# A convolution block on one core: rounding x in a POOL-issued DMA, a bias as a Mish argument, and later reads of small products

### What does this kernel compute?

```python
xh = conv1x1(gn(x), w_in, b_in)                     # 128 -> 256 channels
kernels = (relu(mean(xh) @ kg_w1.T + kg_b1) @ kg_w2.T + kg_b2).reshape(b, 256, 3, 3)
y = depthwise_conv3x3(xh, kernels)                  # a kernel for every image and channel
x = x + conv1x1(y * tanh(softplus(y)), w_out, b_out)
x = x + relu(real(ifft(linear(fft(gn(x), axis=1)))))
```

### What does the change do?

Five things change.

- **hi** is no longer written by ACT. POOL issues a DMA from x in HBM into the ring (`high`), and the DMA rounds float32 to float16. The first three are issued ahead of the loops, then `high(n + 3)` in strip n, behind POOL's second `tap_add`. POOL's `cast` (lo) waits for that DMA. It is a second read of x from HBM.
- **The last column's bias** becomes a second, small Mish pass on ACT: columns 0 to 70 with beta, column 71 (4 values wide) with beta_last, a sum over six taps that `bias_out` makes once an image. The matmul L666 goes. In the first half of strip 0 and the second of strip 15 the matmul over 288 columns stays.
- **ACT reads small products later:** `pooled_out` and `layer1_bias` behind the first tap product of the strip, `kernels_out` behind the second.
- **POOL's small work** of strips 12 and 13 and the halves in 14 and 15 go behind the first `tap_add`; `hidden_low` goes to the head of strip 13.
- **The tap matrices:** the third moves from the first half of strip 15 to the second, its halves to the head of the next image's strip 0. There PE waits for the matrix to have been read out of the bank, and does layer 1 and product_out of half 0 between the sixth and seventh tap of conv.

```diff
@@ ScalarE
-                act(spent[:, 0:TAPS], bk[:], ACT.Copy, accum_out=beta[:, i % 2:i % 2 + 1]).then_inc(s_beta, 1)
+                act(spent[:, 0:TAPS], bk[:], ACT.Copy, accum_out=beta[:, i % 2:i % 2 + 1])
+                act(spent[:, TAPS:TAPS + 6].rearrange("p (y x) -> p y x", x=2),
+                    bk[:].rearrange("p (y x) -> p y x", x=3)[:, :, 0:2], ACT.Copy,
+                    accum_out=beta_last[:, i % 2:i % 2 + 1]).then_inc(s_beta, 1)
...
-                act(hi[:, 8 * j:8 * j + 8, :], rows_of(strip(n)), ACT.Copy).then_inc(s_hi, 1)
...
-                act(conv_mish(n, t), conv_out(t), ACT.Mish, bias=beta[:, par:par + 1]).then_inc(s_wa, 1)
+                b0, b1 = beta[:, par:par + 1], beta_last[:, par:par + 1]
+                dst, src = conv_mish(n, t), conv_out(t)
+                if edge_tile(n, t):
+                    act(dst, src, ACT.Mish, bias=b0).then_inc(s_wa, 1)
+                else:
+                    act(dst[:, :, 0:CW - 1], src[:, :, 0:CW - 1], ACT.Mish, bias=b0)
+                    act(dst[:, :, CW - 1:CW], src[:, :, CW - 1:CW], ACT.Mish, bias=b1).then_inc(s_wa, 1)
@@ TensorE
-                    if tap == ORDER[0]:
-                        if s + t == 0:
-                            mm(o, vb[:, i % 2, :], valid[:, 0:4, :], start=False, stop=False)
-                        elif s == STRIPS - 1 and t == 1:
-                            mm(o, vb[:, i % 2, :], valid[:, 2:6, :], start=False, stop=False)
-                        else:
-                            mm(o[:, :, CW - 1:CW], vb[:, i % 2, :], valid[:, 1:5, CW - 1:CW], start=False, stop=False)
+                    if tap == ORDER[0] and edge_tile(n, t):
+                        v0 = 0 if s == 0 else 2
+                        mm(o, vb[:, i % 2, :], valid[:, v0:v0 + 4, :], start=False, stop=False)
...
+                if s == 0:
+                    eng.wait_ge(s_wt, 3 * b + 3)
...
-                conv(n, 0, slice(5, TAPS))
+                first = n % STRIPS == 0
+                conv(n, 0, slice(5, 6 if first else TAPS))
                 if m >= 0:
                     layer1(m, 0)
                 if n >= 1:
                     product_out(n - 1, 0)
+
+                if first:
+                    conv(n, 0, slice(6, TAPS))
@@ VectorE
-                if s == 15 and build:
-                    tap_matrices(b + 1, 2, small_bank(1))
...
-                if s == 14 and build:
-                    tap_matrices(b + 1, 1, small_bank(0))
+                if s >= 14 and build:
+                    tap_matrices(b + 1, s - 13, small_bank(0))
@@ GpSimd
+            def high(n):
+
+                b, s, j = n // STRIPS, n % STRIPS, n % 4
+                if n >= 3:
+                    eng.wait_ge(s_cv, 2 * (n - 3) + 1)
+                if n >= 4:
+                    eng.wait_ge(s_xm, 3 * (n - 4) + 3)
+                    eng.wait_ge(s_lo, n - 3)
+                eng.dma_start(hi[:, 8 * j:8 * j + 8, :].rearrange("p r c -> p (r c)"),
+                              x[b, :, s * SP:(s + 1) * SP]).then_inc(s_hi[j], 16)
...
+            for n in range(3):
+                high(n)
             cast(0)
             cast(1)
...
+                if s == 13 and b < B - 1:
+                    hidden_low(b + 1)
 
                 eng.wait_ge(s_tap, NB * n + 1)
+                if s == 0 and b >= 1:
+                    taps_halves(b, 2)
...
+                if n + 3 < N:
+                    high(n + 3)
```

More of the change, by code:

```diff
@@ L103, in conv_preact_kernel @@
         lb = few(2)
-        beta = few(2)
+        beta, beta_last = few(2), few(2)
         bp = [few(2), few(2)]
@@ L141, in conv_preact_kernel @@
         s_valid = sem("s_valid")
-        s_hi = sem("s_hi")
+        s_hi = [sem(f"s_hi{j}") for j in range(4)]
         s_lo = sem("s_lo")
@@ L223, in conv_out, with edge_tile @@
             return psA[:, t, 0:4 * CW].rearrange("p (r c) -> p r c", c=CW)
+        def edge_tile(n, t):
+            return (n % STRIPS, t) in ((0, 0), (STRIPS - 1, 1))
         def conv_mish(n, t):
@@ L484, in _ @@
             eng.wait_ge(s_zero, 5)
-            cast(0)
-            cast(1)
             stats_group("x", 0, small_bank(0))
@@ L512, in slot @@
                     mish_conv(n - 1, 1)
[L513 to L520, removed]
                 if n >= 2:
@@ L526, in slot @@
                     tap_product(n + 1, 0)
+                if s == 12 and build:
+                    pooled_out(b + 1, small_bank(1))
+                if s == 3 and b >= 1:
+                    layer1_bias(b - 1, small_bank(1))
+                if n + 1 < N:
                     tap_product(n + 1, 1)
+                if s == 13 and build:
+                    kernels_out(b + 1, small_bank(1))
                 mish_conv(n, 0)
@@ L744, in small_0 @@
                 b, s = n // STRIPS, n % STRIPS
-                if 12 <= s and b < B - 1:
+                if 12 <= s < 15 and b < B - 1:
                     eng.wait_ge(s_wa, 2 * n)
@@ L778, in small_1 @@
                 b, s = n // STRIPS, n % STRIPS
-                if b < B - 1 and s in (10, 12, 13, 14):
+                if b < B - 1 and s in (10, 12, 13, 14, 15):
                     eng.wait_ge(s_wa, 2 * n + 1)
@@ L786, in small_1 @@
                         bias_rows(b + 1, small_bank(0))
-                    if s == 14:
-                        spread(b + 1, 1, small_bank(0))
+                    if s >= 14:
+                        spread(b + 1, s - 13, small_bank(0))
                 if b >= 1 and s == 1:
@@ L1096, in fold_1 @@
                 P.tensor_scalar(lpt[:, i % 2, :], lt[:], st["1"]["r"][:, 0:1], None, ALU.mult).then_inc(s_lpt, 1)
+            def high(n):
[7 more added lines that the diff above has]
+                              x[b, :, s * SP:(s + 1) * SP]).then_inc(s_hi[j], 16)
             def cast(n):
                 j = n % 4
-                eng.wait_ge(s_hi, n + 1)
+                eng.wait_ge(s_hi[j], 16 * (n // 4 + 1))
+                if n < STRIPS:
+                    eng.wait_ge(s_first[n], 16)
+                else:
+                    eng.wait_ge(s_xin[n % 4], 16 * (n // 4 - 3))
                 P.tensor_tensor(lo[:, 8 * j:8 * j + 8, :], rows_of(strip(n)), hi[:, 8 * j:8 * j + 8, :],
@@ L1142, in slot @@
                 build = b < B - 1
+                if n + 1 < N:
+                    tap_add(n + 1, 1)
                 if s == 12 and build:
@@ L1147, in slot @@
                 if s in (14, 15) and build:
-                    taps_halves(b + 1, 0 if s == 14 else 2)
-                if n + 1 < N:
-                    tap_add(n + 1, 1)
+                    taps_halves(b + 1, s - 14)
                 if m >= 0:
@@ L1161, in slot @@
                 if s == 12 and build:
-                    hidden_low(b + 1)
                     weights_halves(b + 1)
-                if s == 14 and build:
-                    taps_halves(b + 1, 1)
                 if s == 1 and b >= 1:
```

16 lines of the change are left out of this document (1 added, 15 removed).

### What did one profiled run look like?

One profiled execution on the slowest core, in us unless ns is written; L12 is line 12 of the kernel. 1 busy time (PEld: TensorE's weight loads), 2 busy tenths in 40 slices (PEclk: granted clock), 3 DMA queues, 4 the chain that ended last, 5 costly groups with the idle time before them and its releaser, 6 DMA issues.

```text
span 3895.3 us, 65845 instructions
## 1 busy us (share of the span) xinstructions
PE 3759.3 (97%) x22348; PEld 2259.9 (58%) x22348; DVE 3525.0 (90%) x4778; ACT 3448.4 (89%) x5604; POOL 2632.5 (68%) x2132
## 2 busy tenths in 40 slices
PE   4899999999999999999999999999999999999998
PEld 2555655656555555555556555565655556556554
DVE  5899989899998989989899898998989899899996
ACT  4988999898998989989899998999989999898875
POOL 3456676776767767677777767767677776777763
PEclk8999999999999999999999999999999999999999
DMA  3112333333233333333333332333333233231223
GB/s 139 64 46 85 109 108 110 103 109 114 98 114 103 109 109 105 113 104 109 103 112 111 104 110 102 112 111 103 109 104 113 105 109 111 103 113 71 74 73 124
DMA packets 111292, 401.86 MB, mean 103 GB/s; under 512 B 13232, under 2 KB 14320, under 8 KB 110704
## 3 DMA queue, kind: packets, MB, share of 16 engines
q1 hardware_dynamic: 110960, 397.66, 29.5%
HBM read 263.39 MB, written 134.22 MB: 102 GB/s over the span
## 4 chain that ended last, share of the span: by engine, by line
PE 77%; ACT 7%; POOL 4%; issue 3%; DVE 2%; ACTq 0%; POOLq 0%
PE psA L657 35%; PE psBO L703 19%; PE psL L712 9%; PE psBO L681 2%; PE psBO L683 2%; PE psBO L682 2%; ACT tprod L413 2%; POOL tsum L1110 2%; PE psBO L692 1%; ACT XS L454 1%; PE psBO L694 1%; PE psBO L693 1%; ACT xh L386 1%; PE psA L666 1%; DVE accS L924 1%
## 5 line engine op out<-in xcount | busy, mean ns | idle before, releaser
L657 PE MATMUL psA<-hi,wa 128*128 128x288 f16 (+4 forms) x9792 | 1938.6, 280 | 0.8 <-DVE wtmp L881 0.8
L912 DVE SCALAR_TENSOR_TENSOR accB<-xh,vectors,accB 128x1024 f32<-128x1024 f32 x1280 | 1640.1, 1281 | 0.0
L1110 POOL TENSOR_TENSOR tsum<-tsum,tprod 128x1024 f32<-128x1024 f32 x512 | 1210.6, 2364 | 315.9 <-ACT tprod L413 315.9
L924 DVE SCALAR_TENSOR_TENSOR accS<-side,vectors,accS 128x448 f32<-128x448 f32 x2048 | 1398.6, 683 | 24.1 <-ACT accS L422 14.9
L657 PE MATMUL psA<-lo,wa 128*128 128x288 f16 (+5 forms) x4896 | 1322.0, 280 | 0.0
L657 PEld LDWEIGHTS psA<-hi,wa 128*128 128x128 f16 x9792 | 926.8, 98 | 328.7 <-issue 63.0
L703 PE MATMUL psBO<-wm,woutt 128*128 128x512 f32 x2048 | 963.2, 593 | 3.6 <-DVE X L934 2.1
L1114 POOL TENSOR_TENSOR X<-X,zt 128x512 f32<-128x512 f32 x480 | 612.4, 1276 | 464.3 <-DVE accB L912 394.7
L1102 POOL TENSOR_TENSOR lo<-X,hi 128x1024 f16<-128x1024 f32 x256 | 547.6, 2139 | 359.2 <-ACT hi L371 356.9
L703 PEld LDWEIGHTS psBO<-wm,woutt 128*128 128x128 f32 x2048 | 386.5, 190 | 482.4 <-issue 481.0
L413 ACT ACTIVATE tprod<-xh,vectors 128x1024 f32<-128x1024 f32 x512 | 583.6, 1140 | 31.4 <-POOL tsum L1110 29.4
(11 more groups left out here) (166 smaller groups left out, 3434.6 us busy)
## 6 DMA issues: line engine op xcount, KB each, us to landing
X<-in_x_dram SPq DMA_DIRECT2D x256, 512.0 KB, 3.3
out_dram<-X SPq DMA_DIRECT2D x256, 512.0 KB, 2.6
XS<-in_x_dram SPq DMA_DIRECT2D x240, 512.0 KB, 3.3
X<-in_w_t_dram SPq DMA_DIRECT2D x2, 1152.0 KB, 17.6
w1t<-in_w_t_dram SPq DMA_DIRECT2D x1, 256.0 KB, 2.8
wint<-in_w_in_t_dram SPq DMA_DIRECT2D x1, 128.0 KB, 2.3
woutt<-in_w_out_t_dram SPq DMA_DIRECT2D x1, 128.0 KB, 2.8
wm<-in_cos_m_dram SPq DMA_DIRECT2D x1, 64.0 KB, 4.1
```

The source lines that it names most:

```text
L657: last = mm(o[:, r:r + q, 0:cols], w, src[:, at:at + q, SIDE + dx - 1:SIDE + dx - 1 + cols], start=(tap == ORDER[0] and w is wh and src is ...
L912: V.scalar_tensor_tensor(out=rows_of(accB[:]), in0=xh[:, 8 * j + dy:8 * j + dy + 8, dx:dx + W], scalar=kk[i % 2][:, TAPS + k:TAPS + k + 1] ...
L924: V.scalar_tensor_tensor(out=side_out(), in0=side[:, 8 * j + dy:8 * j + dy + 8, dx:dx + SIDE], scalar=kk[i % 2][:, k:k + 1], in1=side_out( ...
L1110: P.tensor_tensor(tsum[:], tsum[:], tprod[:], ALU.add).then_inc(s_ta, 1)
```

### How fast was the old version?

| what | us |
|---|---|
| median of 3 runs (3896.47 to 3899.86) | 3897.74 |
| the profiled execution | 3897.35 |
| its span | 3895.3 |
| PE busy in it | 3759.3 |
| DVE busy | 3525.0 |
| ACT busy | 3448.4 |
| POOL busy | 2632.5 |

### What happened to the run time?

The kernel now needs 2.5% less time.

The changed kernel takes **3799.25 us** (median of 4 runs, 3798.16 to 3800.3), the kernel before 3898.8 on the same chip: ratio 0.9745, 95% interval 0.9728 to 0.9762. It is 99.5 us faster; the forecast was 3764, a gain of 134. The sign and the largest term came out; a quarter of the gain forecast is missing.

The account below looks back on a forecast made before the run. PE was taken as the bound, 14.18 us an ordinary strip falling to 13.77. Terms 89 + 36 - 4 + 11 - 3 = 129 gave 3768, leaned to 3764 us; range 3735 to 3830.

Parts of the forecast that it names:

- Bias: On PE, removing all 480 bias matmuls saves 0.20 us each where PE is the bound: 89 us.
- the count of 445: Bias matmuls outside the first 19 strips, each taken to save 0.20 us on PE; the other 35 give nothing.
- ACT's later reads: In strips 3, 12 and 13, PE idle behind ACT's waits vanishes: 2.6 us an image, 36 us; bounds 0 to 49.
- hi by DMA: POOL's DMA issue is hidden in its wait for DVE's first tap and lands in time: cost 0 in the loop.
- The limit: Longest time from hi's DMA issue to landing that still lets lo be done for product_b: 6.5 us.
- The landing: hi's DMA takes 4.6 us from issue to landing: SP's 3.3 plus one hold-up of 1.28.
- Matrices: Re-timed tap matrices, strips 15 and 0: PE loses 0.3 us an image, 4 us in all; bounds 0 and 15.
- Image 0 and the start: Image 0 gains 11 us, bounds 2 and 17; three DMAs ahead of the loops lose 3 of at most 10.
- The lean from 3768 to 3764: Total lowered slightly from the terms' sum because part of PE's idle time shows only from start to start.
- (1): Rival: hi's DMA lands too late and PE waits for lo; kernel ends slower, 4096 us at 8 us; chance 0.14.
- (2): Rival: DVE becomes the bound, keeping its waits, with strips of 14.09 us: 3835 us; chance 0.12.
- (3): Rival: the reads' waits move to DVE in strips 14 and 15 and PE in strip 0: 3800 us; chance 0.14.

Follow-up runs that it names:

- the late DMA: Changed kernel with each DMA into hi issued at the head of the next strip, behind POOL's wait for DVE's first tap: 4010.96 us, ratio 1.0283.
- the additions alone: Changed kernel with POOL's two layer 1 additions in strips 3 and 12 moved behind its two tap additions and the DMA: 3895.72 us, ratio 1.0000.

### Why was the prediction right and where it was too large?

**Bias, 89 forecast, 76 measured by undoing.** The price of a matmul was right (0.20 against 0.21), and so was the ordinary strip. The step that failed is the count of 445: it took every strip from 19 on as bound by PE. Strips 3 and 12, 29 of them, were held by POOL and gave nothing, and 15 strips 0 gave nothing either. "Cost 0, hidden under PE" on ACT held, but only since the cast left at the same time: alone the part is worth 43. The prediction's 0.2 a strip for that case would leave 89 - 237 x 0.2 = 42, but by luck: ordinary strips stayed at 13.75 to 13.86, and the loss lies in strips 1, 3, 10, 12 and 13.

**ACT's later reads, 36 forecast, 17 measured** (12.7 of it in strips 19 to 254). This is the term that failed most. ACT's waits in the loop vanished as forecast, from image 2 on each is under 0.3; strips 3 and 12 did not follow. The prediction took PE's idle in the earlier trace rows as caused by ACT alone and asked only when PE needs what is read, not what stood just behind ACT. Next in line was POOL: the rstd chain that feeds the very product that ACT read, then lo and the tap sums, 15.6 us of queue in one strip. The rows were there: the one-column operations of the earlier trace rows, one of them locked for 1.28, stand where an ordinary strip has the 2.50 us of idle of the earlier trace rows. The lower bound of 0 "if the waits only move" was the right thought without its place.

**hi by DMA, 0 forecast in the loop, about 14 measured** (16.6 undone, 14.3 of it in strips 19 to 254). The limit, 6.6 against 6.5, was right, and the late DMA showed what lies past it. The landing, 4.3 against 4.6, came near, but the 4.6 added to SP's 3.3 a lock that no row shows for a DMA; that it came near is luck as far as these runs tell. What was missed is a gain and a loss: strips 1 and 10, where ACT is full, got 0.6 to 0.8 shorter, and POOL's issue, hidden because POOL "then waits for DVE's first tap anyway", is 0.62 us in the two strips where POOL doesn't wait.

**Matrices, 4 lost forecast, 13 measured;** within its bounds of 0 and 15. The cause is the one named for strip 0, ACT's late Mish; it cost 1.0 us an image, not 0.3.

**Image 0 and the start, 11 - 3 = 8 forecast, 4.6 measured** up to the start of strip 19 (349.07 before, 344.47 after), in one execution each. The kernel with the additions alone is the same code up to there and starts strip 19 at 348.21, so the 4.6 is not clear of the spread between executions, and neither are its pieces. The start is 3.5 us longer at strip 3; strips 3 to 6 of image 0 give 3.4 us, strips 12 and 13 give 4.5.

**Sum.** Forecast 89 + 36 - 4 + 0 + 8 = 129; undone one by one 76 + 17 - 13 + 17 = 97. Of the 33 us too many, the bias has 13, the reads 19, the matrices 9, and hi with image 0 gives 9 back. The lean from 3768 to 3764 went the wrong way. **The rivals:** (1) did not come, with 2.3 us to spare in the strip shown; (2) neither, since DVE's wait fell to 0.27; (3) comes nearest, its 3800 is the time measured, but by another way: the waits went to POOL's chain and lo in the same strips, not to DVE in 14 and 15, and of its places only strip 0 was one. Its sign there, over 1 us of PE's time in strip 0, was seen.

The Trainium skill's warning in "SBUF — State Buffer" (SBUF: two separate sides), that a DMA from GpSimd can be starved, does not show as a stall in the loop: the landings have a median of 4.3 us, the three ahead of the loops took 8.3 to 12.1, and all others under 6. Whether a part of the 1.0 us over SP's 3.3 is such a hold-up, and whether DVE's operations here are of the kind that the page means, no row tells. Its second rule, that a DVE operation with two SBUF inputs shuts out GpSimd operations that read SBUF, shows again: an operation of 0.19 us took 1.14 (the row at 1952.30) beside DVE's first tap:

```profile
1952.11 1.29 DVE L907 SCALAR_TENSOR_TENSOR accB<-xh,vectors,tsum 128x1024 f32<-128x1024 f32 x1
```

### What carries over to other kernels?

When a wait is taken away, add up the queue of every engine in that strip, not over the span: POOL at 73% of the span had 15.6 us in a row with hardly a wait for another engine, and strips whose length POOL sets don't shrink when PE or ACT get less to do. An operation that "nobody waits for" may stand ahead of a store, and a load behind that store: follow its semaphore through the DMA queue before moving it. A wait of PE can cost more than its idle time: look at the granted clock behind it (3.4 us of idle made a strip 5.2 longer here). And undo each part by itself: here one of the four cost 13 us, and taking it back and moving a few operations on three queues gave 30.

### What was not expected of the hardware?

A DMA issued by POOL that reads 512 KB and writes 256 KB rounded landed in 4.3 us (median; 3.5 at best; medians of 3.8 to 4.9 in the other kernels that issue it) where SP's loads of 512 KB take 3.3, and its issue kept POOL for 0.58 us, 0.62 in the strips of the chain; that is seen in rows, why it takes longer is not. The bias matmul, with 0.18 us of busy time, cost 0.21 of PE each time it was put back. The small Mish pass of 4 values a partition lasted 0.26 us:

```profile
L430 ACT ACTIVATE wm<-psA,vectors 128x4 f32<-128x4 f32 x480 | 122.7, 256 | 0.0
```
